# A four-stage fp32 network kernel: state-space stage with gathered tiles summed by TensorE, other fills, other order of the convolutions

## The edit

In the front, VectorE no longer sums the gathered rows: for each tile it writes four diagonals of the weights (128x128) and TensorE multiplies the four gathered tiles with them and accumulates, which turns the sum as well; a gather into a buffer now waits for TensorE. The convolution of row 1 moves from tiles 12 to 15 of the front into steps 0 to 3 of row 0, which gets a plan of its own, and the sigmoid for row 3 moves from the end of the front to step 2. In each step ScalarE scales two of the four 128x512 tiles of turned delta*u by B and TensorE only turns them; the other two keep the diagonals. GpSimd multiplies by C in two halves, each after two scans. The diff, with the lines of waits and buffers that it also changes:

```diff
--- before.py
+++ after.py
@@ -1339,18 +1339,27 @@
             (4, 1): [("dl", 1, 3)], (5, 1): [("cv", 2, 0)], (6, 1): [("bc", 1, 0)], (7, 0): [("bt", 1, 0)],
             (7, 1): [("cv", 2, 1)], (8, 1): [("cv", 2, 2)], (10, 0): [("du", 1, 0)], (10, 1): [("du", 1, 1)],
             (11, 0): [("du", 1, 2)], (11, 1): [("du", 1, 3)], (13, 1): [("cv", 2, 3)]}
+    FIRST_PLAN = {(0, 1): [("cv", 1, 0)], (1, 1): [("cv", 1, 1)], (2, 1): [("cv", 1, 2)], (3, 1): [("cv", 1, 3)],
+                  (4, 1): [("dt", 1, 0)], (5, 1): [("dl", 1, 0)], (6, 1): [("dl", 1, 1)], (7, 1): [("dl", 1, 2)],
+                  (8, 1): [("dl", 1, 3)], (9, 1): [("bc", 1, 0)], (10, 0): [("bt", 1, 0)], (10, 1): [("cv", 2, 0)],
+                  (11, 1): [("cv", 2, 1)], (12, 1): [("cv", 2, 2)], (13, 0): [("du", 1, 0)], (13, 1): [("du", 1, 1)],
+                  (14, 0): [("du", 1, 2)], (14, 1): [("du", 1, 3), ("cv", 2, 3)]}
+
+    SUMMED = 16
     FRONT = {4: [("cv", 0, 0)], 5: [("cv", 0, 1)], 6: [("cv", 0, 2)], 7: [("cv", 0, 3)], 8: [("dt", 0, 0)],
              9: [("dl", 0, 0), ("dl", 0, 1)], 10: [("dl", 0, 2), ("dl", 0, 3)], 11: [("bc", 0, 0), ("bt", 0, 0)],
-             12: [("cv", 1, 0), ("du", 0, 0), ("du", 0, 1), ("du", 0, 2), ("du", 0, 3)],
-             13: [("cv", 1, 1)], 14: [("cv", 1, 2)], 15: [("cv", 1, 3)]}
+             12: [("du", 0, 0), ("du", 0, 1), ("du", 0, 2), ("du", 0, 3)]}
 
     def planned(b, n, late):
-        return [(kind, b + ahead, c) for kind, ahead, c in PLAN.get((n, late), []) if b + ahead < NB]
+        return [(kind, b + ahead, c) for kind, ahead, c in (PLAN if b else FIRST_PLAN).get((n, late), [])
+                if b + ahead < NB]
 
     order = [use for t in range(TT) for use in FRONT.get(t, [])]
     order += [use for b in range(NB) for n in range(NS) for late in range(2) for use in planned(b, n, late)]
     use_no = {use: i for i, use in enumerate(order)}
     FILLS = 3
+
+    SCALED = 2
 
 
 
@@ -1377,7 +1386,8 @@
         relu = sb("v_relu", [P, NC, T], stack=st)
         du = relu
         duT = [sb("v_duT", [P, NT, C], stack=st), sig]
-        bd = [sb(f"v_bd{s}", [P, NT, P], stack=st) for s in range(2)]
+        bd = [sb(f"v_bd{s}", [P, NT - SCALED, P], stack=st) for s in range(2)]
+        scaled = [sb(f"v_sc{s}", [P, SCALED, C], stack=st) for s in range(2)]
         bT = [sb(f"v_bT{s}", [P, NT, 2 * NS], stack=st) for s in range(2)]
         dtT = sb("v_dtT", [P, T], stack=st)
         bcT = sb("v_bcT", [2 * NS, T], stack=st)
@@ -1422,7 +1432,7 @@
                     for n in range(NS):
                         m = b * NS + n
                         if m >= RING:
-                            sp.wait_ge(v_hc, ZERO + m + 1 - RING)
+                            sp.wait_ge(v_hc, ZERO + 2 * (m + 1 - RING))
                         sp.dma_start(ring[n % RING][:], C_dram[n:n + 1].to_broadcast([P, T])
                                      ).then_inc(v_ring[n % RING], 16)
 
@@ -1432,7 +1442,10 @@
                 for t in range(TT):
                     p = t % NT
                     if t >= NT:
-                        pool.wait_ge(d_mix[p], ZERO + t // NT * TOPK)
+                        if t - NT < SUMMED:
+                            pool.wait_ge(d_done[p], ZERO + t // NT)
+                        else:
+                            pool.wait_ge(d_mix[p], ZERO + t // NT * TOPK)
                     for k in range(TOPK):
                         pool.indirect_dma_start(
                             out=yk[p][k], out_offset=None, in_=Ye,
@@ -1465,15 +1478,17 @@
                     pool.wait_ge(v_ring[m % RING], ZERO + m // RING * 16 + 16)
                     if m >= 2:
                         pool.wait_ge(v_y, ZERO + m - 1)
-                    pool.wait_ge(v_h, ZERO + (m + 1) * NC)
-                    pool.tensor_tensor(hC[m % 2][:], h[m % 2][:],
-                                       ring[m % RING][:].rearrange("p (o t) -> p o t", o=1).to_broadcast([P, NC, T]),
-                                       ALU.mult).then_inc(v_hc, 1)
-                    if m == 1:
+                    for half in range(2):
+                        two = slice(half * 2, half * 2 + 2)
+                        pool.wait_ge(v_h, ZERO + m * NC + half * 2 + 2)
+                        pool.tensor_tensor(hC[m % 2][:, two, :], h[m % 2][:, two, :],
+                                           ring[m % RING][:].rearrange("p (o t) -> p o t", o=1).to_broadcast([P, 2, T]),
+                                           ALU.mult).then_inc(v_hc, 1)
+                    if m == 3:
                         gated(NB - 1)
-                    if b + 1 < NB and n == 6:
+                    if b + 1 < NB and n == (6 if b else 10):
                         delta_of(b + 1)
-                    elif b + 1 < NB and n == 7:
+                    elif b + 1 < NB and n == (7 if b else 11):
                         product(b + 1)
 
             @block.tensor
@@ -1483,8 +1498,15 @@
                     pe.wait_ge(d_mix[p], ZERO + TOPK * (t // NT + 1))
                     if t >= NT:
                         pe.wait_ge(d_x, ZERO + t - NT + 1)
-                    for c in range(NC):
-                        mm = pe.transpose(ps_y[p][:, c * P:c * P + P], mixed[p][:, c * P:c * P + P], ident[:])
+                    if t < SUMMED:
+                        pe.wait_ge(d_y[p], 16 * TOPK * (t // NT + 1))
+                        for c in range(NC):
+                            for k in range(TOPK):
+                                mm = pe.matmul(ps_y[p][:, c * P:c * P + P], yk[p][k][:, c * P:c * P + P],
+                                               mixed[p][:, k * P:k * P + P], start=k == 0, stop=k == TOPK - 1)
+                    else:
+                        for c in range(NC):
+                            mm = pe.transpose(ps_y[p][:, c * P:c * P + P], mixed[p][:, c * P:c * P + P], ident[:])
                     mm.then_inc(d_done[p], 1)
 
                 def convolve(b, c):
@@ -1551,8 +1573,12 @@
                     if k >= FILLS:
                         pe.wait_ge(v_h, ZERO + k - FILLS + 1)
                     for tt in range(NT):
-                        mm = pe.matmul(ps_d[k % FILLS][:, tt * P:tt * P + P],
-                                       duT[m // NS % 2][:, tt, c * P:c * P + P], bd[m % 2][:, tt, :], start=True, stop=True)
+                        there = ps_d[k % FILLS][:, tt * P:tt * P + P]
+                        if tt < SCALED:
+                            pe.transpose(there, scaled[m % 2][:, tt, c * P:c * P + P], ident[:])
+                        else:
+                            mm = pe.matmul(there, duT[m // NS % 2][:, tt, c * P:c * P + P], bd[m % 2][:, tt - SCALED, :],
+                                           start=True, stop=True)
                     mm.then_inc(v_f, 1)
 
                 def add_up(m):
@@ -1562,7 +1588,7 @@
                             pe.wait_ge(v_out, ZERO + b * NC)
                         else:
                             pe.wait_ge(d_x, ZERO + TT)
-                    pe.wait_ge(v_hc, ZERO + m + 1)
+                    pe.wait_ge(v_hc, ZERO + 2 * m + 2)
                     for r in range(NC):
                         for c in range(NC):
                             mm = pe.matmul(ps_y[r][quarter[c], :], eye[quarter[r], :], hC[m % 2][quarter[r], c, :],
@@ -1663,13 +1689,17 @@
                         turned_du(b, c).then_inc(v_wf, 1)
 
                 def row(b):
-                    act.wait_ge(v_wf, ZERO + use_no["bt", b, 0] + 1)
+                    act.wait_ge(v_wf, ZERO + use_no["du", b, NT - 1] + 1)
                     for n in range(NS):
                         m = b * NS + n
                         if m >= 2:
                             act.wait_ge(v_f, ZERO + (m - 1) * NC)
-                        for tt in range(NT):
-                            ins = act.activation(bd[m % 2][:, tt, :], ident[:], ACT.Copy, scale=bT[b % 2][:, tt, n:n + 1])
+                        for tt in range(SCALED):
+                            act.activation(scaled[m % 2][:, tt, :], duT[b % 2][:, tt, :], ACT.Copy,
+                                           scale=bT[b % 2][:, tt, n:n + 1])
+                        for tt in range(SCALED, NT):
+                            ins = act.activation(bd[m % 2][:, tt - SCALED, :], ident[:], ACT.Copy,
+                                                 scale=bT[b % 2][:, tt, n:n + 1])
                         ins.then_inc(v_bd, 1)
                         for use in planned(b, n - 1, 0):
                             take(*use)
@@ -1682,6 +1712,10 @@
                                            ).then_inc(v_da, 1)
                         for use in planned(b, n - 1, 1):
                             take(*use)
+                        if m == 2:
+                            sigmoid(NB - 1)
+                            act.wait_ge(v_sig, ZERO + NB)
+                            act.activation(sig[:], sig[:], ACT.Copy, scale=g["tfs"][:, NB - 1:NB]).then_inc(v_sig, 1)
 
```

(10 more changed lines are left out.)

## The program it belongs to

```python
# expert layer: each token takes TOPK = 4 of 16 experts, weight c
y, _ = lax.scan(step, y0, (Wg, Wu, Wd, coeff.T))      # y + h @ wd.T * c[:, None]
x = x + (y + z)
# state-space mixer, x: (b, l, d) = (4, 512, 512), n = 16 states
u_bld = conv(x, conv_w, 4 taps, causal, per channel) + conv_b
x_dbl = einsum('bld,ed->ble', u_bld, xproj_w)
dt, Bm, Cm = x_dbl[..., :128], x_dbl[..., 128:144], x_dbl[..., 144:]
delta = softplus(dt @ dtproj_w.T + dtproj_b)
A = -exp(A_log)
deltaA = exp(delta[..., None] * A)
deltaBu = delta[..., None] * Bm[:, :, None, :] * u_bld[..., None]
h = deltaA * h + deltaBu            # over l
y = einsum('bdn,bn->bd', h, C_l) + u_bld * D_skip
x = x + y
```

## Where the time went without the edit

| what | value |
|---|---|
| median time (3 runs, 2512.74 to 2519.99) | 2517.5 us |
| profiled execution: time, span | 2526.23 us, 2524.6 us |
| granted TensorE clock over the span | 0.921 |
| PE, DVE, ACT, POOL busy over the span | 84%, 67%, 41%, 22% |
| front of the stage, first gathered tile weighed to first scan | 1631.9 to 1757.4 us |
| rows 0 to 3, first scan to the last addition to X | 1757.4 to 2169.9 us |
| idle time of VectorE before the 256 scans, released by TensorE's fills | 105.7 of 115.9 us |
| ScalarE, four scaled diagonals (L1672), four exponentials (L1681) of a step | 1.28 us, 2.56 us |
| ScalarE, copy of 128x512 from PSUM (L1646) | 0.60 us |
| GpSimd, sum and product of a row (L1448, L1454), 12 operations in all | 14.0 + 13.0 us |

### One profiled run, no edit

One profiled execution on the slowest core, in us unless ns is written; L12 is line 12 of the kernel. 1 busy time (PEld: TensorE's weight loads), 2 busy tenths in 40 slices (PEclk: granted clock), 3 DMA queues, 4 the chain that ended last, 5 costly groups with the idle time before them and its releaser, 6 DMA issues. The chain is left out here.

```text
span 2524.6 us, 34515 instructions
## 1 busy us (share of the span) xinstructions
PE 2124.3 (84%) x11910; PEld 1202.0 (48%) x11911; DVE 1687.1 (67%) x2203; ACT 1026.9 (41%) x2028; POOL 566.0 (22%) x334
## 2 busy tenths in 40 slices
PE   0579998985999969999899999578999999598872
PEld 0245554542454435555555555323676677343331
DVE  8689999992143128888879851264676779547866
ACT  1266666652120014334334432124766777333220
POOL 0000000000123610110010000271777788300000
PEclk9989999987999989999999999756999999799986
DMA  2513031303002434462352221371111111401001
GB/s 96 196 42 134 26 134 35 114 26 140 2 1 79 187 132 164 163 214 97 128 212 100 94 81 66 142 209 39 39 40 38 42 46 51 131 0 33 17 0 33
DMA packets 115049, 222.39 MB, mean 88 GB/s; under 512 B 11760, under 2 KB 28656, under 8 KB 114928
## 3 DMA queue, kind: packets, MB, share of 16 engines
q1 hardware_dynamic: 95216, 152.58, 18.0%
q0 software_dynamic: 19712, 68.17, 7.8%
HBM read 140.89 MB, written 79.82 MB: 87 GB/s over the span
## 5 line engine op out<-in xcount | busy, mean ns | idle before, releaser
L1757 DVE TENSOR_TENSOR_SCAN v_h<-v_dA,bank 128x512 f32<-128x512 f32 x256 | 297.2, 1208 | 115.9 <-PE bank L1554 105.7
L1469 POOL TENSOR_TENSOR v_hC<-v_h,v_c 128x2048 f32<-128x2048 f32 x64 | 290.9, 4547 | 137.4 <-DVE v_h L1757 137.2
L1200 PE MATMUL bank<-wg,xgT 128*128 x640 | 211.8, 475 | 30.1 <-DMA wd<-in_WdT 30.1
L1221 PE MATMUL bank<-wd,hT 128*128 (+1 forms) x480 | 221.1, 596 | 8.8 <-DVE hT L1295 8.8
L1206 PE MATMUL bank<-wu,xgT 128*128 x640 | 202.6, 459 | 0.0
L1200 PEld LDWEIGHTS bank<-wg,xgT 128*128 128x128 f32 x640 | 125.0, 196 | 124.6 <-issue 76.2
L1681 ACT ACTIVATE v_dA<-v_delta,v_A 128x512 f32<-128x512 f32 x256 | 163.4, 711 | 5.9 <-DVE v_h L1757 5.9
L1554 PEld LDWEIGHTS bank<-v_bd,v_duT 128*128 128x128 f32 x1024 | 126.7, 201 | 44.5 <-issue 22.7
L655 ACT ACTIVATE prob<-bank,nmax 128x128 f32<-128x128 f32 (+3 forms) x256 | 131.2, 530 | 39.4 <-DVE nmax L731 39.3
L1257 ACT ACTIVATE xgT<-bank 128x512 f32<-128x512 f32 x80 | 47.8, 597 | 233.5 <-PE bank L1193 233.5
L1554 PE MATMUL bank<-v_bd,v_duT 128*128 128x128 f32 x1024 | 135.3, 289 | 7.3 <-ACT v_bd L1672 7.3
(11 more groups left out here) (322 smaller groups left out, 3933.3 us busy)
## 6 DMA issues: line engine op xcount, KB each, us to landing
Xe_scratch<-zeros SPq DMA_DIRECT2D x16, 1280.0 KB, 11.8
xg<-Xe_scratch SPq DMA_DIRECT2D x80, 256.0 KB, 2.8
Ye_scratch<-ys SPq DMA_DIRECT2D x80, 256.0 KB, 2.0
v_c<-C_scratch SPq DMA_DIRECT2D x64, 256.0 KB, 3.1
wg<-in_WgT POOLq DMA_DIRECT2D x16, 704.0 KB, 6.0
wu<-in_WuT POOLq DMA_DIRECT2D x16, 704.0 KB, 7.1
wkb_f<-in_f SPq DMA_DIRECT2D x32, 256.0 KB, 2.8
wd<-in_WdT POOLq DMA_DIRECT2D x16, 512.0 KB, 7.7
```

Of the source, the lines that this page charges most:

```text
L1200: mm = pe.matmul(ps_g[p][:, 0:I], xgT[p][:, c, :], wg[:, bass.ds(par * GW + c * I, I)], start=c == 0, stop=c == NC - 1)
L1221: mm = pe.matmul(ps_y[:], hT[p][0:w, j, :], wd[0:w, bass.ds(par * DW + j * C, C)], start=j == 0, stop=j == len(IJ) - 1)
L1469: pool.tensor_tensor(hC[m % 2][:], h[m % 2][:], ring[m % RING][:].rearrange("p (o t) -> p o t", o=1).to_broadcast([P, NC, T]), ALU.mult).t ...
L1757: dve.tensor_tensor_scan(h[m % 2][:, c, :], dA[m % 2][:, c, :], ps_d[k % FILLS][:], 0.0, ALU.mult, ALU.add).then_inc(v_h, 1)
```

## A guess before measuring

TensorE was taken to bound steps without preparation before; after, ScalarE binds row 2 and the scans row 3. Rows about 32 us less and the first scan about 10 us earlier make about 42 us less: 2475 us, range 2442 to 2503.

## On the chip

The kernel now needs 1.1% less time.

The changed kernel took 2491.9 us (median of 4 runs, 2482.1 to 2493.2) against 2517.0 us before: ratio 0.9893, 95% interval 0.9864 to 0.9922, about 25 us less. Timed again beside other runs of the kernel before (2521.0 us) it took 2486.6 us, ratio 0.9879 (0.9850 to 0.9908), 34 us less.

The account below looks back on a forecast made before the run.

Parts of the forecast that it names:

- the two terms of the sum: In the stage: the rows save about 32 us and the first scan comes about 10 us earlier, together about 42 us.
- The front: Before the first scan: without the sigmoid at its end, the first scan comes about 10 us earlier.
- the rows: From the first scan to the last addition to X: the four rows save about 32 us.
- the shorter fill: In each step of the rows: turning two of four tiles takes about 0.9 us off TensorE.
- Row 0: First row: its 15 us saved go to four more convolutions of 3.64 us, so it stays about even.
- Row 2: Third row, about 109 us before: ScalarE binds near 90 us, saving about 15 us.
- Row 1: Second row, about 105 us before: TensorE stays near 63 + 30 us, saving about 12 us.
- row 3: Last row: only some 0.25 us a step is usable before the scans bind; 4 to 8 us saved with the shorter tail.
- hold the clock up: In the front, at a granted clock of 0.57 before: the long 128x128 matmuls of the sums should keep the clock up.
- TensorE's part: In the front: sums 61 us, four convolutions 15, projections, softplus and turning with waits about 30, near 110 us in all.
- The feared case: In the front: clock stays low throughout, sums about 120 us, front some 190, time about 2550 us; chance of slower 0.06.
- shorter tail: End of row 3: the product in halves shortens the tail, counted within that row's 4 to 8 us.

## Review

### Why the prediction was right in its range and wrong on its terms

The prediction was 2475 us, 42 us less, with a range of 2442 to 2503. Measured were 2491.9 and in a second comparison 2486.6 us, 25 to 34 us less. Direction and range held; the gain was smaller, and the two terms of the sum were off in opposite ways. The front gained 12 to 13 us more than forecast and the rows 18 to 23 us less, so it is partly luck that the total stayed in the range.

**The main cause of the gain is the shorter fill.** With that part alone on the old kernel the rows fell from 415.0 to 394.7 us and the time from 2521.0 to 2503.9 us; with everything but that part the time was 2516.1 us, the old time: the front was then 17.4 us shorter than before and the rows, which had taken over the convolution of row 1, 17.3 us longer. Moving the convolution of row 1 out of the front adds 8 to 11 us of the stage on top: with it back there the time was 2500.2 us. The prediction called TensorE the limit of the rows and priced the fills at 0.9 us less a step, and that size was right. TensorE's timeline of the first fills, after:

```profile
1728.45 0.38 PE L1578 MATMUL bank<-ident,v_sc 128*128 128x128 f32 x2
1728.67 0.61 PE L1580 MATMUL bank<-v_bd,v_duT 128*128 128x128 f32 x4
1729.11 0.38 PE L1578 MATMUL bank<-ident,v_sc 128*128 128x128 f32 x2
...
1731.47 3.64 PE L1516 MATMUL bank<-v_R,v_diag 32*32 32x512 f32 x32
```

From start to start two transposes take 0.22 us and two matmuls of the same size 0.44 us, so a fill takes 0.66 us, and one of four matmuls 0.88. That is 0.88 us less a step; by TensorE's busy time in the rows, 416.5 us with four matmuls in each fill and 363.8 with two, it is 0.82. The Trainium skill, on the page "TensorE: Matmul & The Clock Gate", section "Terms", has transpose mode as 4 times faster for FP32; against a float32 matmul of this kernel the traces show a factor of 2, and the measurement decides.

**Row 0 was the step that failed.** The prediction set 15 us of shorter fills against four more convolutions of 3.64 us and had row 0 come out even. It took 130.6 and 132.3 us instead of 123.5. The trace shows two reasons. The first are the steps with a convolution of row 1; their scans, after:

```profile
1729.38 4.55 DVE L1793 TENSOR_TENSOR_SCAN v_h<-v_dA,bank 128x512 f32<-128x512 f32 x4
1736.03 4.55 DVE L1793 TENSOR_TENSOR_SCAN v_h<-v_dA,bank 128x512 f32<-128x512 f32 x4 [2.10 <-PE bank L1580]
```

A convolution occupies TensorE for 3.64 us in one piece at the end of a step. Fills run at most three buffers ahead, and the first fill of the next step comes behind the convolution, so the scans stop for 2.1 us and more each time. The second is the longest wait of the row, before step 15:

```profile
1835.99 4.89 PE L1516 MATMUL bank<-v_R,v_diag 32*32 32x512 f32 x32 [2.27 <-ACT v_sigx L1672]
1842.49 2.47 DVE L1793 TENSOR_TENSOR_SCAN v_h<-v_dA,bank 128x512 f32<-128x512 f32 x2 [8.34 <-PE bank L1580]
```

The new plan of row 0 gives step 14 two pieces in a row, the last turning of delta*u and a convolution of row 2, which share one PSUM buffer. TensorE stood idle for 2.27 us until ScalarE had copied the first out of it, the convolution then took 4.89 us, and the fills of step 15 came behind it. The wait is 8.3 to 10.4 us in all five traces with this plan; with the old plan no wait between two scans of row 0 is longer than 5.3 us. Adding busy times, as the prediction did, leaves both out.

The two parts also have no price of their own. The shorter fills saved row 0 8.5 us on the old kernel (123.5 to 115.0) and 17.4 us beside the moved convolution (148.0 to 130.6); the rest of the change, with the convolution, added 24.5 us to the row without the shorter fills (123.5 to 148.0), and the convolution with its plan 12.2 us with them (118.4 to 130.6).

**Row 2 was taken too long before the change.** The prediction took 109 us for row 2, computed about 90 us for after and put the saving at 15, where these two figures differ by 19. It took 93.4 us, so the second figure was near; but cut at the additions to X row 2 had taken 96.5 us before, and from its first scan to that of row 3 99.9 us, so by either cut it saved only 3 to 4 us. Row 1 saved 10 to 12 us and row 3 5.2 us, as forecast. In all the rows gave 9 to 13.5 us where 32 were forecast. ScalarE's share in this is visible: the scans' wait for exponentials rose from 4.0 to 20.2 us, with a stall of 5.3 us at the end of the softplus in each of rows 0 to 2, and was 3.5 us when the scaled copies were taken away. The prediction had let ScalarE bind in row 2 alone.

**The front gained twice what was forecast, and not by the clock.** The forecast was 10 us, measured were 21.7 and 22.7 us. The prediction said the sums on TensorE would hold the clock up, and they do: 0.93 instead of 0.57, a convolution in 3.64 instead of 7.05 us. But they are 66 us of new work. With the sums back on VectorE the clock fell to 0.61 and the front took 113.8 us, less than the 121 us of the changed kernel. What shortened the front is what left it: with the four convolutions back in it, at a clock of 0.92, it took 142.0 us. In the old kernel these four had cost 26.5 us at the low clock, and the sigmoid with its scaling 3.9 us at the end. The term was mis-sized in what remains: 110 us were forecast for TensorE's part, 102.7 us were measured (1625.7 to 1728.4 us), with 66 for the sums (61 forecast), 15 for the four convolutions and some 22, not 30 and more, for the projections, the softplus, the turning and their waits. And the first scan started 0.9 us after the first fill, where the old kernel took 2.2 us and TensorE had waited 5.9 us for ScalarE before that: ScalarE now prepares two steps while TensorE still sums.

**The feared case did not come.** A low clock through the whole front, with a time near 2550 us, would have needed the sums to run at half speed; most took 3.66 to 3.84 us, five of them 4.7 to 5.5 us.

**Tail and halves.** The forecast of a shorter tail failed: the last addition to X still comes 6.9 us after the last scan, because in row 3 GpSimd is now the engine without a gap and ends 4.6 us, a whole product, behind the scans. Where fills were slow again (all four with diagonals), GpSimd kept up and the tail was 4.7 us. What the halves were worth is small and not settled: with the product whole the rows took 412.5 us and the time was 2499.8 us, but only 2.0 us of it in row 3 and 3.7 us in row 2 are more than kernels with halves show as well. With the convolution of row 1 in the front, the rows took 392.3 us with halves and the rest of the change, and 394.7 us with the shorter fills alone.

### What to carry to other kernels

Where one in-order engine feeds a chain through few buffers, a long piece of side work costs the chain its length beyond those buffers, even if the engine has idle time in the sum: count the stall at the step, not the busy time of the row. Two pieces of side work that share a buffer stall the engine itself when they are planned back to back. Parts of a change that meet in one stretch are priced together: the shorter fills were worth 8.5 us in one plan of row 0 and 17.4 in the other. Work that raises the clock is still work; compare the time of the stretch with and without it before calling the clock a gain. Cut the stretches of a trace at events of the program before taking a difference of two of them as a saving: a row put at 109 us had taken 96.5.

### What the runs showed of the hardware that was not expected

A float32 transpose of 128x128 on TensorE takes half the time of a float32 matmul of the same size (0.11 against 0.22 us from start to start). GpSimd's product of 128x1024 takes 2.32 us back to back (27 in 62.77 us), so two halves take 4.65 us where one of 128x2048 takes 4.55. In the front, convolutions on 32-row tiles with only short transposes between them mostly ran at 1.2 GHz (7.05 us each, in the old kernel and with the sums on VectorE), and most ran at 2.4 GHz (3.64 us each) where 128x128 matmuls of 3.8 us lay between them.
